# Node masks and degree sums made one stage earlier, and a weight split moved behind the fifth copy

### Which function is being tuned?

```python
x = _layernorm(x + L0(x, adj, ...))          # graph convolutions, then LSTMs over windows of nodes
x = _layernorm(x + L1(x, W))                 # softmax(q k^T / sqrt(d) + mask) v, 4 heads
x = _layernorm(x + L2(x, adj, W1, b1, ...))
x = _layernorm(x + L3(x, W, adj, bias))

# in L2: the degree sums
A_norm = A + jnp.eye(n, dtype=A.dtype)
deg = jnp.sum(A_norm, axis=0) + jnp.sum(A_norm, axis=1) - jnp.diagonal(A_norm)
dinv = jax.lax.rsqrt(deg)
A_hat = A_norm * dinv[:, None] * dinv[None, :]
agg = jnp.einsum('nm,bmd->bnd', A_hat, features)

# in L3: the node masks
adj_0 = jnp.diag(jnp.diagonal(adj))
adj_1 = jnp.triu(adj, k=1)
adj_2 = jnp.tril(adj, k=-1)
```

### What was edited?

The three masks are made on GpSimd behind its cast 7 of the last unit rather than behind the second stage's first copy. The degree sums are made on VectorE behind `low` 8 of the last unit rather than behind the first group's second subtraction. The split of `w1` comes behind GpSimd's copy of group 4 rather than of group 3. The instructions are the same.

```diff
@@ gpsimd
-            cycles(ORDER[:-1], do)
-            do_unit = do
-
             def last_unit():
                 cycles(ORDER[-1:], do_unit)
...
+            def with_masks(at_event, what, n, unit, lane, rr):
+                do_unit(at_event, what, n, unit, lane, rr)
+                if (what, n, unit) == ("cast", 7, UNITS - 1):
+                    mix_masks()
+
+            do_unit = do
+            cycles(ORDER[:-1], with_masks)
...
                     if isinstance(g, int) and g == 0:
                         last_unit()
-                        mix_masks()
                     if isinstance(g, int) and g == 2:
                         prepare()
-                    if isinstance(g, int) and g == 3:
+                    if isinstance(g, int) and g == 4:
                         split_late_weights()
@@ vector
             def with_weights(at_event, what, n, unit, lane, rr):
                 do(at_event, what, n, unit, lane, rr)
+                if (what, n, unit) == ("low", 8, UNITS - 1):
+                    hat_sums()
...
-                    if isinstance(g, int) and g == 0 and part == 1:
-                        hat_sums()
                     if isinstance(g, int) and g == 1 and part == 1:
                         hat_scaled()
```

More of the change, by code:

```diff
@@ L706, in do @@
                     ln_rstd(lane, LB).then_inc(rstds[lane], 1)
-            cycles(ORDER[:-1], do)
-            do_unit = do
-            def last_unit():
-                cycles(ORDER[-1:], do_unit)
             def mix_masks():
@@ L723, in mix_masks, with last_unit @@
                       .then_inc(adjk_made, 1)
+            def with_masks(at_event, what, n, unit, lane, rr):
[4 more added lines that the diff above has]
+            cycles(ORDER[:-1], with_masks)
+            def last_unit():
+                cycles(ORDER[-1:], do_unit)
             def do(what, part, g, place):
@@ L1069, in do @@
                     ln_apply(xcols(unit, LC), h_f[lane], lane, LB).then_inc(x1_kept[lane], 1)
[L1071 to L1081, removed]
             def hat_sums():
@@ L1099, in hat_sums, with with_weights @@
                   .then_inc(hat_work_done, 1)
+            def with_weights(at_event, what, n, unit, lane, rr):
+                do(at_event, what, n, unit, lane, rr)
+                if (what, n, unit) == ("low", 8, UNITS - 1):
+                    hat_sums()
+                what = "gates" if what == "low" else what
+                if (what, n, unit) in CHUNK_BEHIND:
+                    weights_low(CHUNK_BEHIND[(what, n, unit)])
+                if (what, n, unit) == ("gcn", 1, 1):
+                    gate_bias()
+                if (what, n, unit) == ("gates", 2, 0):
+                    mask_parts()
+            cycles(ORDER, with_weights)
             def hat_scaled():
```

### Where does the old version spend its time?

The page is one execution under the profiler, slowest core; times in us unless marked ns, Lnnn a source line. Parts: engine busy times, 40 slices in busy tenths (PEclk is TensorE's granted clock), DMA queues, the critical chain, the costliest instruction groups (busy, mean ns, idle before and its releaser), DMA issues. The chain is left out here.

```text
span 1312.1 us, 29582 instructions
## 1 busy us (share of the span) xinstructions
PE 1236.3 (94%) x10292; PEld 1052.7 (80%) x10292; DVE 1031.5 (79%) x2412; ACT 957.9 (73%) x1873; POOL 364.1 (28%) x650
## 2 busy tenths in 40 slices
PE   6999999999999999998778999999999697999997
PEld 6799989989998998898656777777777433899986
DVE  3778777878787787778567999999999477887885
ACT  5876787677668768776447999999998485576665
POOL 0111121112112121211113444433443100545453
PEclk9999999999999999999889999999999798999999
DMA  3000100100010010001000000000000000223231
GB/s 129 1 1 17 33 0 1 33 17 1 17 33 1 1 33 16 1 1 37 1 1 18 26 25 24 24 24 24 32 24 25 32 0 16 71 83 95 81 96 57
DMA packets 20001, 37.93 MB, mean 29 GB/s; under 512 B 3280, under 2 KB 5328, under 8 KB 19792
## 3 DMA queue, kind: packets, MB, share of 16 engines
q1 hardware_dynamic: 19920, 36.86, 8.6%
HBM read 20.08 MB, written 16.78 MB: 28 GB/s over the span
## 5 line engine op out<-in xcount | busy, mean ns | idle before, releaser
L859 ACT ACTIVATE early_scratch<-banks,consts 128x256 f32<-128x256 f32 (+2 forms) x624 | 310.4, 566 | 107.3 <-PE banks L411 104.0
L409 PE MATMUL banks<-early_rounded 128*128 128x256 f32 (+2 forms) x1040 | 344.4, 331 | 20.1 <-DVE early_rounded L1055 17.4
L410 PE MATMUL banks<-early_rounded 128*128 128x256 f32 (+2 forms) x1040 | 339.2, 326 | 0.0
L411 PE MATMUL banks<-early_rounded 128*128 128x256 f32 (+2 forms) x1040 | 339.1, 326 | 0.0
L409 PEld LDWEIGHTS banks<-early_rounded 128*128 128x128 f32 x1040 | 198.0, 190 | 38.1 <-issue 13.5
L703 POOL CAST early_rounded<-early_scratch 128x336 fp32r<-128x336 f32 (+2 forms) x160 | 92.3, 587 | 467.6 <-DVE early_scratch L1050 467.6
L411 PEld LDWEIGHTS banks<-early_rounded 128*128 128x128 f32 x1040 | 197.9, 190 | 13.1
L410 PEld LDWEIGHTS banks<-early_rounded 128*128 128x128 f32 x1040 | 198.0, 190 | 12.1
L815 ACT ACTIVATE attention_scratch<-banks 128x512 f32<-128x512 f32 x256 | 139.4, 604 | 31.8 <-PE banks L1473 18.9
L866 ACT ACTIVATE early_scratch<-early_scratch 128x336 f32<-128x336 f32 (+2 forms) x176 | 87.7, 517 | 47.3 <-DVE early_scratch L1041 32.4
L1050 DVE TENSOR_TENSOR early_scratch<-early_scratch 128x336 f32<-128x336 f32 (+2 forms) x176 | 95.5, 553 | 31.6 <-ACT early_scratch L866 27.9
(11 more groups left out here) (161 smaller groups left out, 2593.4 us busy)
## 6 DMA issues: line engine op xcount, KB each, us to landing
early_scratch<-in_x_dram SPq DMA_DIRECT2D x16, 512.0 KB, 3.5
x_away<-attention_scratch SPq DMA_DIRECT2D x32, 256.0 KB, 2.0
late_scratch<-x_away SPq DMA_DIRECT2D x32, 256.0 KB, 2.7
out_dram<-late_scratch SPq DMA_DIRECT2D x32, 256.0 KB, 2.0
x_all<-in_WihT_dram SPq DMA_DIRECT2D x1, 1024.0 KB, 7.8
x_all<-in_WhhT_dram SPq DMA_DIRECT2D x1, 768.0 KB, 9.9
wqkv<-in_Wqkv_dram SPq DMA_DIRECT2D x1, 192.0 KB, 7.0
kept_scratch<-in_W_dram SPq DMA_DIRECT2D x1, 192.0 KB, 2.5
```

The lines of the kernel that those rows point to most:

```text
L409: pe.matmul(out, wt[0], mv[0], start=start, stop=False)
L410: pe.matmul(out, wt[1], mv[0], start=False, stop=False)
L411: return pe.matmul(out, wt[0], mv[1], start=False, stop=stop)
L859: nc.scalar.activation(gate_f[lane][gate][:, 0:cols], bank(bank_set("lstm", n, unit), gate)[:, 0:cols], ACT.Tanh if gate == G else ACT.Sig ...
```

### How long did it take before?

| what | value |
|---|---|
| time, median of 3 runs | 1309.82 us (1308.92 to 1310.52) |
| the profiled execution | 1313.78 us, span 1312.1 us |
| busy, TensorE / VectorE / ScalarE / GpSimd | 94% / 79% / 73% / 28% |
| GpSimd's first two copies of attention | 668.71 and 678.66 us |
| the three masks on GpSimd | 677.88 us, 0.83 us together |
| the eight instructions of the degree sums on VectorE | 685.31 to 687.08 us |
| a steady group (fifth mask to sixth on TensorE) | 719.73 to 730.22 us, 10.49 us |
| TensorE's granted clock, 700 to 708, 708 to 712 and 712 to 716 us | 1.00, 0.62, 0.96 |
| TensorE busy, 704 to 708 us | 0.69 of 4.00 us |

### What did the forecast say?

In attention's first groups no single engine was taken as full: a loop of waits between VectorE and TensorE, with VectorE holding the chain. The gain of 3.7 - 0.1 = 3.6 us gave 1306.2 us, range 1304.4 to 1308.6.

### Faster or slower?

Change in run time: -0.34%.

The changed kernel takes 1305.55 us (median of 20 runs, 1304.2 to 1307.49), the kernel before 1309.89 us (20 runs beside it). The ratio is 0.9966, 95% interval 0.9959 to 0.9972, or 3.7 to 5.4 us of 1309.89; the medians are 4.34 us apart. The profiled execution took 1305.19 us, its span is 1303.5 us. The lines of the kernel moved a little: GpSimd's addition of x L747 is now L751, the split L763 is L767, the scaling L919 is L923, the mask L1450 is L1454, and VectorE's L1037, L1087, L1117, L1131, L1143 are L1041, L1078, L1123, L1135 and L1147.

The account below looks back on a forecast made before the run.

Parts of the forecast that it names:

- About 3.6 us is all that TensorE can gain there, and VectorE's chain shifts by 3.4 to 3.9 us: Attention's first groups: TensorE can gain about its 3.62 us idle before the fourth mask; VectorE's chain shifts 3.4 to 3.9 us.
- Taking the degree sums away gives 0.4 us, as the next sum then waits for ScalarE's exponentials: Attention's first groups, VectorE at 685 us: removing 1.77 us of degree sums gives about 0.4 us of the gain, not 1.7.
- The masks are on no path there: Attention's first groups: the masks' 0.8 us of GpSimd work lies on no path.
- The slow clock after TensorE's pause is not on the chain: Slow clock of 708 to 712 us, after TensorE's pause: should go too, but the chain there runs over VectorE.
- The sums may push the last unit's next cell back by 0.1 us: Last unit: degree sums fill VectorE's 1.65 us gap almost exactly and may push the next cell back by 0.1 us.
- Carried rigidly through the steady groups: Steady groups of attention: the summed gain of 3.6 us is carried through them rigidly.
- The other side of the forecast: Steady groups entered in another phase: each of 24 looped groups 0.2 us longer, 4.8 us in all, giving about 1311.0 us.

### Why was the prediction right, and where its sizes were off?

The forecast was 1306.2 us (1304.4 to 1308.6) and faster; the time is 1305.55 us. The forecast gain was 3.6 us, the medians are 4.34 us apart.

Places in a trace are counted in us from the start of the last normalisation of the first stage (VectorE L524), as each execution comes to it at another time. Masks and maxima are numbered by attention's groups of 4 batches: the fourth mask opens TensorE's scores of the fourth group, and the fourth maximum is VectorE's first work on them. The clock at the entry to attention is read from the first two products of the keys: 2.08 us at the slow clock (the kernel before, and one of two traces of the changed kernel), 1.12 or 1.13 us at the full clock (the other trace of the changed kernel, and one trace each of the kernels with a part of the change).

**The main cause is that GpSimd no longer stands in the split's wait.** In the kernel before, GpSimd came to the split of the weights at 689.25 us, waited 9.12 us for ScalarE's rounded copy, and could only then add x to the attention result, whose operand had been ready at 694.96 us; VectorE waited 4.39 us for that addition and TensorE then 3.62 us for VectorE. With the split behind GpSimd's fifth copy and nothing else changed, VectorE's wait was 0.37 us and the kernel took 1307.57 us against 1310.01. With the split left in place but ScalarE's rounding made one group earlier, the split's wait was 0.34 us and the kernel took 1305.91 us. Both remove the same wait in different ways and both gain; so it was the wait, and not the 0.73 us of work in GpSimd's order. The second of them is no slower than the changed kernel, which took 1305.55 us and, in a second set of runs, 1306.56 us. So what the early masks and sums add to the time is not shown by the times; the traces below have 0.35 us at the second maximum (slow clock at the entry) and 0.62 us at the fifth mask (full clock).

**"About 3.6 us is all that TensorE can gain there, and VectorE's chain shifts by 3.4 to 3.9 us": right in kind, a little small.** Between the two traces that entered attention at the same slow clock, the first normalisation sums come 4.37 us earlier (22.51 to 18.14), TensorE's fourth mask 3.77 (29.23 to 25.46), VectorE's fourth maximum 3.94 (33.03 to 29.09) and the fifth mask 4.05 us earlier (41.77 to 37.72). This includes what the degree sums give. TensorE gained its whole pause of 3.62 us and 0.15 us more, as its work ahead of the pause ended that much earlier too. The rows of VectorE in the kernel before, then those of VectorE and of TensorE in the second trace of the changed kernel:

```profile
677.96 2.44 DVE L524 TENSOR_SCALAR x_all<-early_scratch,consts 128x128 f32<-128x128 f32 x8 [1.75 <-POOL consts L519]
...
710.99 2.35 DVE L1117 TENSOR_REDUCE consts<-banks 128x8 f32<-128x1024 f32 x2
```

```profile
674.87 2.40 DVE L524 TENSOR_SCALAR x_all<-early_scratch,consts 128x128 f32<-128x128 f32 x8 [1.76 <-POOL consts L519]
...
693.01 0.87 DVE L514 BATCH_NORM_STATS2 consts<-attention_scratch 128x6 f32<-128x128 f32 x4 [0.36 <-POOL attention_scratch L751]
...
703.96 2.34 DVE L1123 TENSOR_REDUCE consts<-banks 128x8 f32<-128x1024 f32 x2
```

```profile
700.33 0.43 PE L1454 MATMUL banks<-mask,ident_bf 32*32 32x512 bf16 x16
...
712.59 0.43 PE L1454 MATMUL banks<-mask,ident_bf 32*32 32x512 bf16 x16
```

**"Taking the degree sums away gives 0.4 us, as the next sum then waits for ScalarE's exponentials": right at the slow clock, a little small at the full one.** With the slow clock at the entry the second maximum came 0.35 us earlier (11.30 to 10.95): the next sum waited 0.82 us for ScalarE's first exponential, which stood behind its table load. With the full clock ScalarE reaches the table load earlier, and taking the sums away brought the second maximum 1.34 us forward (10.83 with the split alone, 9.49 with both). Of that 0.62 us was left at the fifth mask (37.33 to 36.71). The Trainium skill, page "ScalarE: Activation LUTs", section "What ACT_TABLE_LOAD costs", gives about 1283 ns for the load; the traces agree with 1.28 us. The same place adds about 1380 ns for a drain, which does not show here: in the kernel before, the load starts at 683.82 us, 0.01 us behind the end of the operation before it, and the exponential follows at 685.12 us. Timeline of ScalarE, kernel before:

```profile
683.21 0.60 ACT L815 ACTIVATE attention_scratch<-banks 128x512 f32<-128x512 f32 x1 [1.28 <-PE banks L1431]
683.82 1.28 ACT L903 ACT_TABLE_LOAD   x1
685.12 1.06 ACT L903 ACTIVATE attention_scratch<-attention_scratch 128x1024 f32<-128x1024 f32 x1
```

**"The masks are on no path there": right within 0.1 us, as far as the traces show.** The masks were not run apart from the sums. At the full clock the table load starts 0.58 us earlier with them moved (4.63 us with the split alone, 4.05 with all three), but the first exponential then waits 0.49 us for VectorE's subtraction and comes only 0.09 us earlier (5.92 to 5.83).

**"The slow clock after TensorE's pause is not on the chain": right for the kernel before, and not in general.** Before, VectorE went from the fourth maximum to the scaled adjacency without a wait, but only just: TensorE's product for it ended at 713.24 us, and VectorE was free at 713.34. In the kernel with only masks and degree sums moved, the pause was still 3.63 us, the clock behind it was 0.50 and then 0.66, and VectorE had to wait 0.92 us for TensorE; from the fourth mask to the fifth it took 13.45 us, against 12.54 in the kernel before and 12.26 in the kernel with the split alone moved. That kernel took 1310.18 us against 1310.01 (ratio 0.9998, 0.9987 to 1.0009). Its trace was 1.8 us ahead of that of the kernel before at the second maximum (9.48 against 11.30 us), 1.1 at the first normalisation sums (21.42 against 22.51), which waited for the split, and 0.2 at the fifth mask (41.59 against 41.77). Some of this lead is the clock's at the entry and not the sums': the kernel with the split alone moved, the same as the kernel before up to the second maximum, reached it at 10.83 us at the full clock, 0.47 us ahead. So in this trace the wait behind the pause took nearly all that was left of the lead. That the early sums are worth something only once the split's wait is gone, and that the whole (about 4.2 us) therefore gains more than its parts (about 2.6 and 0.3 us), fits this but is not shown: the intervals of the three gains allow a plain sum as well.

**"The sums may push the last unit's next cell back by 0.1 us": missed, it costs nothing.** The two cells are 4.72 us apart after and 4.74 us before (659.01 and 663.75). The sums take the place of VectorE's idle time there.

**"Carried rigidly through the steady groups": right.** From the fifth mask to the last, all six traces (the kernel before, the changed kernel twice and the three with a part of the change) have 283.32 us. The other side of the forecast, a loop entered in another phase at 0.2 us a group, would show here and does not. The first and last mask rows of that stretch, timeline of TensorE, kernel before and then kernel after:

```profile
719.73 0.43 PE L1450 MATMUL banks<-mask,ident_bf 32*32 32x512 bf16 x16
...
1003.05 0.43 PE L1450 MATMUL banks<-mask,ident_bf 32*32 32x512 bf16 x16
```

```profile
713.00 0.43 PE L1454 MATMUL banks<-mask,ident_bf 32*32 32x512 bf16 x16
...
996.32 0.43 PE L1454 MATMUL banks<-mask,ident_bf 32*32 32x512 bf16 x16
```

Open is how the rest of the time is spread between kernels. From the last mask to the second product of layer three the traces fall into two groups, 38.2 to 38.6 us (both of the changed kernel, and that of the kernel with only ScalarE's rounding moved) and 40.0 to 40.4 us (the other three). Whether that hangs on the kernel or on chance can't be said from one or two traces of each. The difference is of the size by which the split moved alone (1307.57 us) and the rounding moved alone (1305.91 us) differ, though their first groups agree to 0.16 us.

### What carries over to other kernels?

Where a helper's wait is hung into an engine's list ahead of work that another engine waits for, the wait is served to everybody behind it, however idle that engine is: GpSimd was 28% busy over the kernel and still held the chain for about 4 us. Look for an engine whose idle time ends on one operand while the next instruction's operand has long been there, and move either the waiter back or its source forward. Work taken off an engine pays only up to the next wait on its chain: with the split's wait left in place, the kernel with the early masks and sums took 1310.18 us against 1310.01. So look for the longer wait behind it first.

### What did the runs show of the hardware?

The granted TensorE clock at one and the same place differs between executions of one program. For the changed kernel the two first products of the keys took 1.12 us in one trace and 2.08 us in another, and the granted clock from 672 to 680 us was 0.95 and 0.79. The two traces lie 1.0 us apart at the fifth mask (36.71 and 37.72 us). The Trainium skill, page "TensorE: Matmul & The Clock Gate", section "What's actually happening", says that the same kernel meets a different number of slow matmuls from run to run; these two traces agree. So a difference of two spans (8.6 us here) is not the difference of two kernels (4.34 us): the stretches outside attention's first groups made up 3.5 us of it.

A pause of 3.62 us on TensorE in the middle of attention, with the clock at 1.00 up to 708 us, was followed by 0.62 from 708 to 712 us in the kernel before; without the pause the changed kernel had 1.00 all the way from 680 to 746 us. Its table by stretch has for the same two stretches:

```profile
704.00:708.00 4.00, 2.34 (x20) 2.07 (x18) 2.91 (x4) 1.87 (x4) 2.52 (x8) 1.00 0.01 4
708.00:712.00 4.00, 4.00 (x49) 2.75 (x48) 3.21 (x5) 3.27 (x8) 0.00 (x0) 1.00 0.00 0
```

The last value but two is the granted clock. The two levels are 1.2 and 2.4 GHz, so 0.62 is a mixture of both within the stretch.
